# Graph attention with sorted edges: elementwise work of the edge ordering moves from VectorE to GpSimd

## The edit

GpSimd takes over the products of the folded weights (VectorE keeps the reduction), and the small parts of the right rows and the bias of both halves of the blocks. The first half is placed after the first scatter and a wait for the end of the first pick, the second half directly behind the second scatter. On VectorE the statistics of one group of rows move ahead of the folding, and the small constants and the pairs' blocks are computed behind the hot batches of the first and the second pick.

```diff
@@ -565,8 +565,24 @@
                 for j in range(SHARE):
                     g.indirect_dma_start(out=moved[nth], out_offset=bass.IndirectOffsetOnAxis(ap=place_i[R0, j:j + 1], axis=0), in_=moving[R0, j, :],
                                          in_offset=None).then_inc(d_moved[nth], 16)
+            def beside_pick(first, end):
+
+                blocks = slice(first, end)
+                g.wait_ge(right_hi.sem, end)
+                g.tensor_tensor(xr_lo[:, blocks, :], as_float(xr_lo[:, blocks, :]), as_float(xr_hi[:, blocks, :]), ALU.subtract)
+                g.tensor_tensor(linear[:, blocks, 1, :], as_float(linear[:, blocks, 1, :]), as_float(linear[:, blocks, 0, :]), ALU.subtract).then_inc(*right_split.up(end - first))
+                g.wait_ge(twice_normed.sem, end)
+                g.wait_ge(d_bias, 32)
+                g.tensor_tensor(state[:, blocks, :], state[:, blocks, :], over(gat_bias, 1, end - first), ALU.add).then_inc(*biased.up(end - first))
+            g.wait_ge(att_split.sem, 1)
+            for side, w in enumerate((w_left, w_right)):
+                g.wait_ge(d_w[side], 16)
+                g.tensor_tensor(products[side].rearrange("p (k n) -> p k n", n=D), w, over(att_linear, 1, KC), ALU.mult).then_inc(*att_weighted.up())
             scatter(0)
+            g.wait_ge(picked.sem, BATCHES)
+            beside_pick(0, SPLIT_FIRST)
             scatter(1)
+            beside_pick(SPLIT_FIRST, NB)
 
             def gather(n, rows=None):
 
@@ -1296,12 +1312,6 @@
                     out_ap = r3[:, 0:half, :] if n > 2 else place[R0, :].unsqueeze(1)
                     v.tensor_tensor(out_ap, r3[:, 0:half, :], r3[:, n - half:n, :], ALU.add).then_inc(*vo.up())
                     n -= half
-                if radix == HIGH:
-                    v.wait_ge(constants.sem, 1)
-                    v.tensor_reduce(is_head[:, :], ident[:, :].rearrange("p (g h) -> p h g", h=HEADS), AX.X, ALU.add)
-                    v.tensor_reduce(is_run[:, :], ident[:, :].rearrange("p (g h) -> p g h", h=HEADS), AX.X, ALU.add)
-                    v.tensor_copy(ident_half, ident[:, :]).then_inc(*vo.up())
-                    v.tensor_copy(to_rows[:, :].rearrange("q (g h) -> q g h", h=HEADS), over(ident[0:HEADS, 0:HEADS], 1, SG))
                 v.wait_ge(*vo.now())
                 divide(place_hi[R0, :], quotient[R0, :], place[R0, :], by).then_inc(*vo.up())
                 v.wait_ge(*vo.now())
@@ -1340,16 +1350,6 @@
                         v.wait_ge(hot_once.sem, n + 1)
                         v.tensor_tensor(pick_src[n % 2][R0, :, 0:out_rows, :], pick_dst[n % 3][R0, :, 0:out_rows, :], by_four(src_half, n, out_rows), ALU.mult).then_inc(*hot_src.up())
 
-            def beside_pick(first, end):
-
-                blocks = slice(first, end)
-                v.wait_ge(right_hi.sem, end)
-                v.tensor_tensor(xr_lo[:, blocks, :], as_float(xr_lo[:, blocks, :]), as_float(xr_hi[:, blocks, :]), ALU.subtract)
-                v.tensor_tensor(linear[:, blocks, 1, :], as_float(linear[:, blocks, 1, :]), as_float(linear[:, blocks, 0, :]), ALU.subtract).then_inc(*right_split.up(end - first))
-                v.wait_ge(twice_normed.sem, end)
-                v.wait_ge(d_bias, 32)
-                v.tensor_tensor(state[:, blocks, :], state[:, blocks, :], over(gat_bias, 1, end - first), ALU.add).then_inc(*biased.up(end - first))
-
             def x_average(nth, g):
                 for b in range(g * TWO, (g + 1) * TWO):
                     if nth:
@@ -1369,14 +1369,10 @@
                 v.wait_ge(*vo.now())
                 v.scalar_tensor_tensor(x_shift[:, nth, blocks], x_moments[:, nth, blocks, 0], -1.0, x_scale[:, nth, blocks], ALU.mult, ALU.mult).then_inc(*x_scaled[nth].up())
 
-            def fold_weights(side, w):
-
-                v.wait_ge(d_w[side], 16)
-                v.wait_ge(*att_split.now())
-                p = products[side]
-                v.tensor_tensor(p.rearrange("p (k n) -> p k n", n=D), w, over(att_linear, 1, KC), ALU.mult).then_inc(*att_weighted.up())
-                v.wait_ge(*att_weighted.now())
-                v.tensor_reduce(wa[:, :, side, :], p.rearrange("p (k h c) -> p k h c", k=KC, c=C), AX.X, ALU.add).then_inc(*att_folded.up())
+            def fold_weights(side):
+
+                v.wait_ge(att_weighted.sem, side + 1)
+                v.tensor_reduce(wa[:, :, side, :], products[side].rearrange("p (k h c) -> p k h c", k=KC, c=C), AX.X, ALU.add).then_inc(*att_folded.up())
 
             def norm_x(first, end):
 
@@ -1412,6 +1408,17 @@
                 v.wait_ge(*vo.now())
                 b3 = base_of[R0, 0:HIGH].rearrange("p (b q) -> p b q", q=HPB)
                 v.tensor_tensor(b3, b3, over(shift[R0, :], 2, HPB), ALU.add).then_inc(*vo.up())
+
+            def small_constants():
+
+                v.wait_ge(constants.sem, 1)
+                v.tensor_reduce(is_head[:, :], ident[:, :].rearrange("p (g h) -> p h g", h=HEADS), AX.X, ALU.add)
+                v.tensor_reduce(is_run[:, :], ident[:, :].rearrange("p (g h) -> p g h", h=HEADS), AX.X, ALU.add)
+                v.tensor_copy(ident_half, ident[:, :]).then_inc(*vo.up())
+                v.tensor_copy(to_rows[:, :].rearrange("q (g h) -> q g h", h=HEADS), over(ident[0:HEADS, 0:HEADS], 1, SG))
+
+            def blocks_of_pairs():
+
                 p3 = passed.rearrange("p (g b) -> p g b", b=NB - 1)
                 v.tensor_tensor(p3, over(pair_at[:, 1:NB], 1, NG), over(iota[:, 0:NG], 2, NB - 1), ALU.is_le).then_inc(*vo.up())
                 v.wait_ge(*vo.now())
@@ -1433,9 +1440,9 @@
             v.tensor_scalar(att_relu, att_linear, 1.0 - SLOPE, None, ALU.mult).then_inc(*vo.up())
             v.wait_ge(*vo.now())
             v.tensor_scalar(att_linear, att_linear, SLOPE, None, ALU.mult).then_inc(*att_split.up())
-            fold_weights(0, w_left)
-            fold_weights(1, w_right)
             norm_x(4, 5)
+            fold_weights(0)
+            fold_weights(1)
             count_digits(LOW)
             norm_x(5, NG2 + 3)
             start_digits(LOW).then_inc(*vo.up())
@@ -1443,7 +1450,7 @@
             v.wait_ge(*vo.now())
             move_last(0)
             hot_batches(0, EP, EJ, place_hi, place_lo)
-            beside_pick(0, SPLIT_FIRST)
+            small_constants()
             v.wait_ge(picked.sem, BATCHES)
             v.wait_ge(d_back[0], 16)
             v.tensor_tensor(digit_i[R0, :], bank[R0, 6, 0:EJ], back[R0, 0:EJ, 0], ALU.add).then_inc(*vo.up())
@@ -1460,7 +1467,7 @@
             v.wait_ge(*vo.now())
             move_last(1)
             hot_batches(1, P, NC, place_lo, place_hi)
-            beside_pick(SPLIT_FIRST, NB)
+            blocks_of_pairs()
             v.wait_ge(picked.sem, 2 * BATCHES)
 
 
```

## What the kernel has to compute

```python
h  = relu(layernorm(x))                                    # x: 1250 x 512, 20000 edges (src, dst)
hn = layernorm(h) * ln1_g + ln1_b                          # graph attention on h
xl, xr = (hn @ Wl), (hn @ Wr)                              # 8 heads of 64
s  = leaky_relu(xl[src] + xr[dst], 0.2)
e  = einsum('ehc,hc->eh', s, att)
alpha = exp(e - max over dst) / (sum over dst + 1e-16)
h  = h + segment_sum(alpha * xl[src], dst) + gat_bias
x  = x + h + gelu(layernorm(h) * ln2_g + ln2_b @ W1 + b1) @ W2 + b2
h  = relu(layernorm(x))                                    # three graph convolutions on h
for i in range(3):
    h = (layernorm(h) * ln_g[i] + ln_b[i]) * rsqrt(out_degree) @ W[i]
    h = segment_sum(h[src], dst) * rsqrt(in_degree) + b[i]
    h = relu(h) if i < 2 else h
out = x + h
```

## The kernel as it stood

| | before |
|---|---|
| median of 3 runs | 1223.69 us |
| profiled execution | 1221.79 us, span 1219.7 us |
| VectorE busy | 1027.1 us (84%) |
| TensorE busy | 1064.5 us (87%) |
| GpSimd busy | 455.8 us (37%) |
| first pick: last hot batch built, pick ended | 110.85 us, 116.33 us |
| second pick: last hot batch built, pick ended | 209.28 us, 215.44 us |
| first gather issued | 218.47 us |
| VectorE: comparison and reduction for the pairs' blocks (L1416, L1418), cast (L1420) | 0.98, 0.98, 0.19 us |
| VectorE: small constants (L1301 to L1304) | 160.66 to 161.41 us |
| GpSimd: scatters of the first and second pick | 67.77 to 102.00 us, 163.44 to 196.00 us |

### Profiler output for the unedited kernel

How to read it: one execution, slowest core, us unless ns; L and a number is a source line. 1 busy time by engine, 2 the same in 40 slices (tenths; PEclk the granted TensorE clock), 3 DMA queues, 4 the chain that set the end, 5 groups by cost and what they waited for, 6 DMA issues and landing times.

```text
span 1219.7 us, 16011 instructions
## 1 busy us (share of the span) xinstructions
PE 1064.5 (87%) x5023; PEld 772.7 (63%) x5023; DVE 1027.1 (84%) x1459; ACT 679.0 (56%) x1264; POOL 455.8 (37%) x412
## 2 busy tenths in 40 slices
PE   3979879677667662999999997899999999999998
PEld 2568457455445442555555554798887889889896
DVE  8999999899999988999999998857677687664934
ACT  4610310477777753888888887675655664333320
POOL 2063053677777772777887780000012000000000
PEclk9989989789998985999999998899999999999999
DMA  5000000577777782677677774101000120010002
GB/s 196 36 10 7 26 19 7 140 208 212 210 214 201 207 199 58 175 203 198 196 196 194 198 189 122 56 1 27 1 20 25 59 70 18 1 44 1 1 1 86
DMA packets 43435, 122.84 MB, mean 101 GB/s; under 512 B 7838, under 2 KB 8626, under 8 KB 43352
## 3 DMA queue, kind: packets, MB, share of 16 engines
q0 software_dynamic: 29184, 93.81, 28.9%
q1 hardware_dynamic: 14168, 27.98, 6.9%
HBM read 116.13 MB, written 5.59 MB: 100 GB/s over the span
## 4 chain that ended last, share of the span: by engine, by line
PE 44%; ACT 11%; DVE 2%; issue 1%; ACTq 1%; DVEq 0%
PE bank L863 11%; PE bank L823 9%; PE bank L809 8%; PE bank L879 7%; PE bank L771 6%; ACT counts L1049 5%; PE bank L782 3%; ACT hot L936 3%; ACT arena L934 3%; ACTq L1045 1%; DVE stat L1241 0%; PE bank L615 0%; DVE w_lo L1694 0%; ACTq L1049 0%; DVE state L1652 0%
## 5 line engine op out<-in xcount | busy, mean ns | idle before, releaser
L577 POOL DMA_INDIRECT arena<-left_table,arena x352 | 375.5, 1067 | 162.2 <-issue 96.2
L771 PE MATMUL bank<-arena,hot 128*128 128x512 f32 x352 | 177.4, 620 | 0.9 <-DVE den_parts L1604 0.9
L710 PE MATMUL bank<-xr_hi,hot_t 128*128 x176 | 84.6, 481 | 71.8 <-ACT bank L1022 71.4
L863 PE MATMUL bank<-counts_r,ns 128*128 128x512 f32 (+2 forms) x720 | 137.1, 349 | 0.0
L863 PEld LDWEIGHTS bank<-counts_r,ns 128*128 128x128 f32 x720 | 125.6, 188 | 10.4
L1049 ACT ACTIVATE counts<-bank 128x1280 f32 x88 | 108.9, 1237 | 29.5 <-issue 20.5
L1022 ACT ACTIVATE bank<-arena 128x1024 f32<-128x1024 f32 x88 | 90.4, 1027 | 54.3 <-DMA arena<-left_table,arena 49.9
L1512 DVE SCALAR_TENSOR_TENSOR arena<-bank,arena 128x1024 f32<-128x1024 f32 x88 | 107.7, 1224 | 13.9 <-PE bank L710 11.3
L782 PE MATMUL bank<-arena 128*128 128x512 bf16 x528 | 112.5, 349 | 0.3 <-ACT counts L1049 0.3
L1514 DVE TENSOR_REDUCE arena<-arena 128x16 f32<-128x1024 f32 x88 | 107.4, 1220 | 3.0
L1599 DVE TENSOR_TENSOR arena<-arena 128x1024 f32<-128x1024 f32 x88 | 107.1, 1217 | 0.0
(11 more groups left out here) (252 smaller groups left out, 2178.3 us busy)
## 6 DMA issues: line engine op xcount, KB each, us to landing
arena<-left_table,arena POOLq DMA_INDIRECT x352, 3.8
arena<-in_x_dram SPq DMA_DIRECT2D x18, 256.0 KB, 5.1
arena<-in_L_gnn_W_dram SPq DMA_DIRECT2D x8, 512.0 KB, 5.1
arena<-in_L_gnn_W_dram SPq DMA_DIRECT2D x2, 1536.0 KB, 10.8
arena<-in_L_gnn_W_dram SPq DMA_DIRECT2D x3, 1024.0 KB, 5.3
left_table<-arena SPq DMA_DIRECT2D x10, 260.0 KB, 2.0
out_dram<-state SPq DMA_DIRECT2D x9, 256.0 KB
arena<-in_L_gnn_Wl_dram SPq DMA_DIRECT2D x1, 1024.0 KB, 7.9
```

The costliest lines, as they stand in the source:

```text
L577: g.indirect_dma_start(out=gathered[n % DEPTH][:, i, :], out_offset=None, in_=left_table, in_offset=bass.IndirectOffsetOnAxis(ap=src_of[:, ...
L710: ins_ = t.matmul(bank[:, 2 * (n % ZRING) + i, :], mine, part[:, bass.ds(at, 1), :].rearrange("p b n -> p (b n)"), start=False, stop=(part ...
L771: t.matmul(bank[:, psum, :], as_float(hot[c % 4]), w[:, i, :], start=(i == 0), stop=(i == 1))
L863: ins_ = t.matmul(bank[:, SUM_BANKS[part][k], 0:n], lhs, rhs, start=(s == 0 and half == 0), stop=(s == NB - 1 and half == 1))
```

## Timing with the edit

New time over old: 1.0151, so slower.

The kernel after the change took 1244.25 us, the median of 9 runs (1240.32 to 1247.57), against 1225.58 us for the kernel before, the median of 10 runs: the ratio is 1.0151, with a 95% interval of 1.0129 to 1.0173. It is 18.7 us slower. The profiled execution took 1240.11 us with a span of 1238.4 us (before 1219.7).

What follows compares the result with a forecast made beforehand. VectorE was taken to set the order up to 218 us. Products 0.5 us, first block 9.5 less 0.75, second block 10 less 1 and less 2.15, summed to +16 us: 1240 us, range 1230 to 1247.

Steps and rivals of the forecast that it cites:

- The tails: Ends of both picks, where VectorE waits for TensorE: removing the right rows' 5.6 us of side work there gives nothing back.
- The second half: Second block of right rows' work on GpSimd: 10 us in the hot batches, less 1 hidden by TensorE's lag.
- The first half: First block of right rows' work on GpSimd: 9.5 us on the count of high digits, through two-SBUF-input VectorE work.
- GpSimd needs 2.0 ns per element for two inputs: GpSimd's moved operations: twice 1.0 ns per element, so 4.1 us a product and 5.1 us per large operation.
- The products: Folded weights' two products, 2.29 us each on VectorE, moved to GpSimd: about 0.5 us later, since reductions still wait.
- 2.9 us come off: VectorE's path before the first gathers: pairs' blocks (2.15 us) and small constants (0.75 us) move into the picks' tails.
- What the chain loses passes on to the end: Up to 218 us, before the first gathers, VectorE hardly idles, so its chain's gains or losses reach the end.

## Afterwards

### Why the prediction was right, and where its steps missed

The cause: GpSimd now reads SBUF, the memory on the chip in which these tiles lie, for 11 to 14 us twice, beside a VectorE whose chain sets the order of the work, and VectorE's instructions that meet it wait until the GpSimd instruction ends. The chain loses 10.2 us in front of the count of high digits and 10.9 us in the second pick's hot batches. With the right rows put back on VectorE alone, and everything else of the change kept, the kernel took 1224.41 us, against 1244.25 after the change and 1224.31 before it in the same comparison. With GpSimd filling the small parts with zeros for as long, which writes and doesn't read (the true small parts and the bias are left out), it took 1225.35 us.

The prediction was 1240 us, 16 us above the kernel before, in a range of 1230 to 1247, from a row of the kernel before in which a VectorE subtraction takes 1.74 us in place of 0.68 while GpSimd casts. Measured were 18.7 us more. Its direction and its total held, and so did its cause, that VectorE stands still while GpSimd reads; in the first half this met other instructions than it named. Step by step:

- **The tails, VectorE's waits for the ends of the picks, give nothing back.** Right. VectorE's side work stood where it waited for TensorE: the last hot batch of the first pick started 1.62 us later than before and the pick was read 1.63 us later, and in the second pick it was 20.64 and 20.65 us.
- **The second half costs 10 us in the hot batches, less 1 that TensorE's lag hides.** The size was a little short and nothing was hidden: two hot batches of 1.22 us took 6.67 and 6.58, with the one between them 10.9 us more in all, and the pick was read as long after the last hot batch as before.
- **The first half costs 9.5 us because comparison and scan have two SBUF inputs.** The size was near (10.2 us), the victims were others: a shift and a cast of 160 numbers with one input, 0.24 us each before, took 5.15 and 5.52 us. The comparison started at 129.63 us, when GpSimd had ended at 129.43, so comparison and scan kept their 3.49 and 13.49 us, and this trace doesn't test them. The step that failed is the claim that two inputs are what exposes VectorE here; that the size came near doesn't bear it out. The run in which GpSimd only wrote shows both kinds apart: shift and cast were still held to the end of one filling (1.76 and 2.03 us), hot batches not at all.
- **GpSimd needs 2.0 ns per element for two inputs.** It measured 2.19: 4.49 us for each product of 2048 and 5.59 us for 2560 where VectorE didn't disturb it.
- **The products cost 0.5 us.** The profile after has 1.63 us there. From the start of the first product to the count of the low digits it took 12.49 us before and 13.30 after, so 0.81 belong to the products on GpSimd and the new order: two VectorE instructions of 0.16 us on two numbers per partition were held to 1.17 and 2.90 us, and the second, held until GpSimd's second product ended, put both reductions behind it. The other 0.82 is that the first product started at 18.16 us instead of 17.34, when the left weights had landed; with folding and statistics put back on VectorE it started at 18.53. Why the weights landed later stays open. In the times none of it is visible: with folding and statistics put back the kernel took 1242.60 us.
- **2.9 us come off for the pairs' blocks and the small constants.** They nearly did: 2.15 and 0.61. But TensorE's small sums behind the count of the high digits took 0.67 us more, a term that the prediction did not have. TensorE had been idle for 13.03 us in front of them (2.83 before), and its granted clock was 0.50 in that stretch (0.95 before), the lower of its two levels, 1.2 GHz. With the right rows back on VectorE it had been idle for 3.56 us there and the clock was 0.50 as well, so whether the held digits cost this 0.67 stays open.
- **What the chain loses passes on to the end.** Of 20.66 us at the first gather 18.7 remained. 1.6 us of the difference is a stretch of TensorE in the profile before at a granted clock of 0.51, and in the one after at 1.00. The prediction had no such term: its costs were too small by 4.6 us at the first gather, and this return brought the total nearer to it by luck. From the first gather to the end the profiled executions of this case took 999.3 to 1004.0 us, so the return isn't shown to be an effect of the change.

The Trainium skill's "SBUF — State Buffer" (Practical consequences) puts copies, casts and operations with scalars among those that can take the shared pair of interfaces, against any GpSimd instruction, and two-input operations among those that contend only with GpSimd's reads. By that rule the traces agree in both: held by writes were the shift and the cast, held by reads also the hot batches.

The Trainium skill's "SBUF — State Buffer" (SBUF: two separate sides) has whichever of the two engines starts first hold the pair for its whole instruction. The trace agrees: a GpSimd operation of 0.27 us took 10.38 us beside a scan of VectorE that had started before it.

The Trainium skill's "GPSIMD Engine Reference" (3.1, Elementwise) gives 4497 ns for an addition of 2048 elements on GpSimd and 2293 ns on VectorE. The traces agree, for products of that size: 4.49 us on GpSimd after the change and 2.29 on VectorE before it.

### What to carry to other kernels

Before moving elementwise work from VectorE to GpSimd, look at what VectorE runs in that stretch: here GpSimd took twice as long (5.59 us for 2.82), and a VectorE instruction that met it waited until it ended, so even a shift of 0.24 us became one of 5.15. Work in the tail of a wait was free where it stood, and moving it away gained nothing. The place for GpSimd's work is beside a waiting engine, and there it must also end before the wait does: when GpSimd started each half as the last hot batch was built, the first of its two large operations fell into the wait and the second did not, and the kernel took 1232.34 us. Such a collision could be read ahead of time here, from a place in the profile before where both engines already ran together.

### What the runs showed of the hardware that was not expected

- VectorE instructions of two numbers per partition are held like large ones: 0.16 us became 2.90 us beside a product on GpSimd.
- Plain writes on GpSimd (fillings of 2.23 us) hold VectorE's shift and cast with one input (0.24 us became 1.76 and 2.03), but not its f16 operations with two, which kept 1.22 us.
- Beside GpSimd's reads not every VectorE instruction is held: a pair of row statistics with one input each took 1.29 and 1.27 us beside the products (1.28 before), and the operation with one input in a TensorE bank and one in SBUF, just ahead of the shift that was held to 5.15 us, took 0.32 (0.31 before).
- The scan held a reading GpSimd operation on 40 elements for 10.38 us, until its own end, while the fillings, which only write, kept 2.23 us each beside it.
- Between two VectorE instructions that follow each other GpSimd gets its turn: each of its large operations in the second pick held one hot batch, and was itself lengthened only from 5.59 to 5.95 and 6.55 us.
